# High halves of four kinds of blocks: from a VectorE cast to a second ScalarE pass over the bank

## The edit

For the blocks of down0, query, key and mix, ScalarE now reads the bank a second time and writes the f16 high half itself with the same scale and bias, and it signals after this second pass. VectorE's cast and its wait for that cast are gone; VectorE makes only the subtraction. The signals of the removed casts are dropped. The other splits (rstd, up0, up1, proj) stay as they are.

```diff
@@ ScalarE
 elif stage in ("down0", "down1", "proj"):
     for m in range(lo, hi):
         f = keep(stage, t, m)
         o = product_of(act, stage, t, m)
-        act.activation(f, o[:, 0:N], ACT.Identity, bias=bias(...), scale=INV).then_inc(S[stage + "_out"], 1)
+        own = bias(col, "proj" if stage == "proj" else "ff2", m)
+        a = act.activation(f, o[:, 0:N], ACT.Identity, bias=own, scale=INV)
+        if stage == "down0":
+            a = act.activation(x_h[:, c, m, :], o[:, 0:N], ACT.Identity, bias=own, scale=INV)
+        a.then_inc(S[stage + "_out"], 1)
 elif stage == "query_key":
     for n in range(lo, hi):
         f = keep(stage, t, n)
         o = product_of(act, stage, t, n)
-        act.activation(f, o[:, 0:N], ACT.Identity, bias=qk_bias[:, n:n + 1], scale=INV).then_inc(S["query_key_out"], 1)
+        act.activation(f, o[:, 0:N], ACT.Identity, bias=qk_bias[:, n:n + 1], scale=INV)
+        act.activation((q_h if n < M else k_h)[:, c, n % M, :], o[:, 0:N], ACT.Identity, bias=qk_bias[:, n:n + 1],
+                       scale=INV).then_inc(S["query_key_out"], 1)
 elif stage == "mix":
...
+        act.activation(f, o[:, 0:N], ACT.Identity, bias=bias(col, "qkv", 2 * M + m), scale=INV * INV)
+        act.activation(x_h[:, c, m, :], o[:, 0:N], ACT.Identity, bias=bias(col, "qkv", 2 * M + m), scale=INV * INV
                        ).then_inc(S["mix_out"], 1)
@@ VectorE
+def low(src, high, to, name):
+    dve.tensor_tensor(to, src, high, ALU.subtract).then_inc(S[name], 1)
 def split(src, high, to, hi_name, lo_name, t, n=0):
     dve.tensor_copy(high, src).then_inc(S[hi_name], 1)
     dve.wait_ge(S[hi_name], at(hi_name, t, n))
-    dve.tensor_tensor(low, src, high, ALU.subtract).then_inc(S[lo_name], 1)
+    low(src, high, to, lo_name)
@@ down0, and in the same way query, key and mix
-    split(kept(stage, t, m), x_h[:, c, m, :], x_l[:, c, m, :], "down0_hi", "down0_lo", t, m)
+    low(kept(stage, t, m), x_h[:, c, m, :], x_l[:, c, m, :], "down0_lo")
```

More of the change, by code:

```diff
@@ L168 @@
     "residual": M, "x0_hi": 1, "x0_lo": 1, "up0_out": MH, "up0_hi": MH // 2, "up0_lo": MH // 2, "up0_lo_odd": MH // 2, "down0_out": M,
-    "down0_hi": M, "down0_lo": M, "query_key_out": 2 * M, "q_hi": M, "q_lo": M, "k_hi": M, "k_lo": M, "v_hi": VALUES,
+    "down0_lo": M, "query_key_out": 2 * M, "q_lo": M, "k_lo": M, "v_hi": VALUES,
     "value_out": VALUES, "score_top": QUADS, "score_out": QUADS, "prob_exp": QUADS, "prob_sum": QUADS,
-    "prob_rec": QUADS, "prob_out": QUADS, "turn_hi": QUADS, "turn_out": QUADS, "mix_out": M, "mix_hi": M,
+    "prob_rec": QUADS, "prob_out": QUADS, "turn_hi": QUADS, "turn_out": QUADS, "mix_out": M,
     "mix_lo": M, "proj_out": M, "attended": M, "x1_hi": M, "x1_lo": M, "up1_out": MH, "up1_hi": MH // 2,
@@ L763, in _ @@
                                 o = product_of(act, stage, t, m)
-                                act.activation(f, o[:, 0:N], ACT.Identity, bias=bias(col, "proj" if stage == "proj" else "ff2", m),
-                                               scale=INV).then_inc(S[stage + "_out"], 1)
+                                own = bias(col, "proj" if stage == "proj" else "ff2", m)
[3 more added lines that the diff above has]
+                                a.then_inc(S[stage + "_out"], 1)
                         elif stage == "query_key":
@@ L791, in _ @@
                                 o = product_of(act, stage, t, m)
-                                act.activation(f, o[:, 0:N], ACT.Identity, bias=bias(col, "qkv", 2 * M + m), scale=INV * INV
+                                act.activation(f, o[:, 0:N], ACT.Identity, bias=bias(col, "qkv", 2 * M + m), scale=INV * INV)
+                                act.activation(x_h[:, c, m, :], o[:, 0:N], ACT.Identity, bias=bias(col, "qkv", 2 * M + m), scale=INV * INV
                                                ).then_inc(S["mix_out"], 1)
@@ L854, in kept, with split @@
                         return full[:, plan_full[stage, t, n][0], :]
-                    def split(src, high, low, hi_name, lo_name, t, n=0):
+                    def low(src, high, to, name):
+                        dve.tensor_tensor(to, src, high, ALU.subtract).then_inc(S[name], 1)
+                    def split(src, high, to, hi_name, lo_name, t, n=0):
                         dve.tensor_copy(high, src).then_inc(S[hi_name], 1)
                         dve.wait_ge(S[hi_name], at(hi_name, t, n))
-                        dve.tensor_tensor(low, src, high, ALU.subtract).then_inc(S[lo_name], 1)
+                        low(src, high, to, lo_name)
                     dve.wait_ge(bias_sum, 1)
@@ L901, in _ @@
                                 if n < M:
-                                    split(f, q_h[:, c, n, :], q_l[:, c, n, :], "q_hi", "q_lo", t, n)
+                                    low(f, q_h[:, c, n, :], q_l[:, c, n, :], "q_lo")
                                 else:
-                                    split(f, k_h[:, c, n - M, :], k_l[:, c, n - M, :], "k_hi", "k_lo", t, n - M)
+                                    low(f, k_h[:, c, n - M, :], k_l[:, c, n - M, :], "k_lo")
                         elif stage == "value":
@@ L938, in _ @@
                                 dve.wait_ge(S["mix_out"], at("mix_out", t, m))
-                                split(kept(stage, t, m), x_h[:, c, m, :], x_l[:, c, m, :], "mix_hi", "mix_lo", t, m)
+                                low(kept(stage, t, m), x_h[:, c, m, :], x_l[:, c, m, :], "mix_lo")
                         elif stage == "proj":
```

## The program it belongs to

```python
h = patches @ conv_w.T + conv_b                  # 9216 tokens x 256
h = layer_norm(h, ln_w, ln_b) + positions
identity = h
h = ffn(h)                                       # "up0", gelu, "down0"
h = windowed_attention(h) + identity             # "query_key", "value", "score", "turn", "mix", "proj"
h = ffn(h) + h                                   # "up1", "down1"
h = concat([cls_token, h])                       # 577 per image
h = h + minGRU(minGRU(layernorm(h)))             # two recurrent layers over the tokens
h = h + top2_of_6_experts(layernorm(h))          # three linear layers per expert
```

## The kernel as it stood

| | before |
|---|---|
| median of 3 runs | 2584.09 us |
| profiled execution, its own time | 2582.43 us |
| span of the trace | 2580.7 us |
| PE (matmul) busy | 2147.6 us, 83% |
| DVE (VectorE) busy | 1743.8 us, 68% |
| ACT (ScalarE) busy | 1386.1 us, 54% |
| POOL (GpSimd) busy | 968.0 us, 38% |
| mean granted TensorE clock | 0.912 |
| 120 to 2065 us of the span, about the main stage: PE / DVE / ACT / POOL busy | 1655.23 / 1405.83 / 1077.27 / 719.01 of 1945 us |
| PE waits for POOL before the means of the layernorms (L673) | 101.4 us in 27 waits |
| PE waits for POOL before the variances (L677) | 31.2 us in 14 waits |

### Profiler output for the unedited kernel

How to read it: one execution, slowest core, us unless ns; L and a number is a source line. 1 busy time by engine, 2 the same in 40 slices (tenths; PEclk the granted TensorE clock), 3 DMA queues, 4 the chain that set the end, 5 groups by cost and what they waited for, 6 DMA issues and landing times. The chain is left out here.

```text
span 2580.7 us, 54617 instructions
## 1 busy us (share of the span) xinstructions
PE 2147.6 (83%) x20464; PEld 1464.7 (57%) x20464; DVE 1743.8 (68%) x3841; ACT 1386.1 (54%) x2556; POOL 968.0 (38%) x930
## 2 busy tenths in 40 slices
PE   2989797997979989798897989979874199999933
PEld 1656565665656656565565656656543177777722
DVE  3658769587685867858688695876854566666523
ACT  2556555555555555555565555555543266666600
POOL 4133333433334343433433334333233433433444
PEclk9999898998989989899898999989896599999955
DMA  4000101001010010100101010010001444444288
GB/s 154 2 23 23 38 25 39 32 20 38 25 45 26 20 38 25 47 24 20 38 30 46 25 38 32 20 38 7 26 7 37 157 127 132 136 135 129 93 215 230
DMA packets 75014, 152.43 MB, mean 59 GB/s; under 512 B 9292, under 2 KB 50552, under 8 KB 71304
## 3 DMA queue, kind: packets, MB, share of 16 engines
q1 hardware_dynamic: 59720, 107.83, 13.6%
q0 software_dynamic: 15040, 41.11, 4.6%
HBM read 88.39 MB, written 60.51 MB: 58 GB/s over the span
## 5 line engine op out<-in xcount | busy, mean ns | idle before, releaser
L256 PE MATMUL bank<-x_h,wah 128*128 128x384 f16 x1056 | 355.1, 336 | 1.0 <-DVE x_l L860 1.0
L257 PE MATMUL bank<-x_l,wah 128*128 128x384 f16 x1056 | 354.6, 336 | 0.0
L258 PE MATMUL bank<-x_h,wal 128*128 128x384 f16 x1056 | 353.7, 335 | 0.0
L511 POOL TENSOR_TENSOR hid_l<-full,hid_h 128x384 f16<-128x384 f32 x192 | 180.6, 941 | 357.4 <-ACT hid_h L758 357.4
L256 PE MATMUL bank<-hid_h,wah 128*128 128x384 f16 x768 | 258.7, 337 | 19.4 <-issue 18.7
L257 PE MATMUL bank<-hid_l,wah 128*128 128x384 f16 x768 | 259.2, 338 | 0.0
L258 PE MATMUL bank<-hid_h,wal 128*128 128x384 f16 x768 | 258.5, 337 | 0.0
L1198 POOL DMA_INDIRECT chosen_rows<-ey,goes_to x156 | 155.4, 996 | 255.0 <-DVE eshare L1359 193.5
L756 ACT ACTIVATE full<-bank,col 128x384 f32<-128x384 f32 x384 | 218.5, 585 | 54.9 <-PE bank L258 53.1
L858 DVE CAST hid_h<-full 128x384 f16<-128x384 f32 x192 | 123.7, 644 | 168.1 <-ACT full L756 166.2
L502 POOL TENSOR_TENSOR pat_l<-raw,pat_h 128x2304 f16<-128x2304 f32 x24 | 109.2, 4551 | 224.3 <-ACT pat_h L751 223.2
(11 more groups left out here) (281 smaller groups left out, 6576.5 us busy)
## 6 DMA issues: line engine op xcount, KB each, us to landing
raw<-patches SPq DMA_DIRECT2D x24, 1152.0 KB, 5.2
xs<-sorted_rows SPq DMA_DIRECT2D x78, 258.0 KB, 2.8
yt<-chosen_rows SPq DMA_DIRECT2D x32, 576.0 KB, 5.3
residual_dram<-hin SPq DMA_DIRECT2D x24, 384.0 KB, 2.8
eres<-residual_dram SPq DMA_DIRECT2D x24, 384.0 KB
out<-ob SPq DMA_DIRECT2D x16, 289.0 KB, 4.8
staged<-layer_weights SPq DMA_DIRECT2D x6, 768.0 KB, 6.2
out<-ob SPq DMA_DIRECT2D x16, 288.0 KB, 4.9
```

What stands on the lines that cost most here:

```text
L256: pe.matmul(o, wh, xh, start=(k == 0), stop=False)
L257: pe.matmul(o, wh, xl, start=False, stop=False)
L258: mm = pe.matmul(o, wl, xh, start=False, stop=(k == len(terms) - 1))
L511: pool.tensor_tensor(hid_l[:, k % CH, m, :], full[:, plan_full[stage, k, m][0], :], hid_h[:, k % CH, m, :], ALU.subtract).then_inc(S[stage ...
```

## Timing with the edit

New time over old: 1.0074, so slower.

The changed kernel takes 2603.08 us, the median of 4 runs (2598.56 to 2605.45), against 2583.59 us of the kernel before (4 runs): a ratio of 1.0074, with a 95% interval of 1.0054 to 1.0094. It is 19.5 us slower, outside the forecast range. The profiled execution took 2605.45 us, its span is 2603.6 us, and the mean granted clock is 0.906 where it was 0.912.

A forecast was written before the change was run, and what follows sets the result against it. TensorE sets the pace but waits, with VectorE saturated around the second tile's query and key blocks; 11 to 14 us over twelve pairs plus about 4 us gives 2584 - 16 = 2568 us, range 2548 to 2588.

The forecast's parts named there:

- VectorE works without a gap ahead of the second tile's scores: Stretch around the second tile's query and key blocks: VectorE is saturated and stands behind TensorE's waits; the change acts there.
- a second ScalarE pass costs about 0.5 us: ScalarE, 192 added passes: three in a row took 1.60 us, so about 98 us added, most falling into idle time.
- the scores would start about 1.2 us earlier: Second tile's scores: ScalarE done at about 1219.0, last subtraction near 1219.5, against a scores start of 1220.84 before.
- The work behind follows some 0.9 us earlier: Work after the second tile's scores: 0.9 us earlier, with twelve pairs of tiles 11 to 14 us saved.
- 4 us for the first tile: First tile's query and key blocks and the casts that ran against GpSimd: about 4 us more saved.
- sentence for the other side: ScalarE's full queue: second passes push patch cast, exponentials and recurrent activations back half a microsecond each; about 2600 us; slower 0.13.
- a quarter of the added 98 us: ScalarE's added passes: this share lands on the path, while little of VectorE's time was on it; about 2600 us.
- the strongest rival: ScalarE carries too much, each added pass costs; 6/16 of 19.5 us for 72 of 192 passes; no separate chance given.
- the mean of 615 ns which the forecast counted on: VectorE's k_h casts running against GpSimd, 615 ns in the mean; part of the about 4 us more to be saved.

## Review

### Why the prediction was wrong

**What was right.** The forecast said that VectorE works without a gap ahead of the second tile's scores, that a second ScalarE pass costs about 0.5 us, and that the scores would start about 1.2 us earlier, with ScalarE instead of VectorE setting that time. The passes follow each other at 0.46 us, ScalarE's wait of 1.53 us for one of the four float32 slots is gone, the last low half of the key now waits for ScalarE, and the scores start 1.67 us earlier in the pair that was read.

**The step that failed.** The forecast then said "The work behind follows some 0.9 us earlier", made 11 to 14 us of that over twelve pairs of tiles, and with 4 us for the first tile came to 16 us. It took VectorE's own queue for all that lies between the scores and the next layernorm mean. In truth that stretch ends on another chain: ScalarE's patch cast, GpSimd's subtraction `pat_l` of 4.55 us, VectorE's softmax normalisation, the residual sum `hin`, GpSimd's half sum, TensorE's mean. VectorE starts the normalisation while `pat_l` runs, and it is done only 0.42 us after `pat_l` ends, in both kernels. The six blocks just ahead of the patch cast (two of the first tile's mixing, four of the second tile's query and key) now cost ScalarE twelve passes instead of six, so the cast starts 0.47 us later, counted from the pair's first mean. The normalisation started 1.38 us earlier and took 3.00 us in place of 1.15. TensorE was early, waited 8.36 us instead of 6.23 for the second layernorm mean of the pair, and made it 0.47 us later than before, not 0.9 us earlier. The forecast had named the push on the patch cast in its sentence for the other side, at about 2600 us, with a chance of 0.13 for slower. The push came at the size it gave, half a microsecond. But it had not followed the cast to what waits for it; its 2600 us came from a quarter of the added 98 us of ScalarE's time, and that this lies near the measured 2603 us is luck.

**The main cause** is this hold: GpSimd's patch subtraction, placed later by the added passes, blocks VectorE's normalisation and with it the mean. With that subtraction cut to half its columns the changed kernel went from 0.74% above the kernel before to 0.17% below it, while the same cut left the kernel before where it was (ratio 0.9999). With the patch cast moved forward in ScalarE's order and the subtraction started right behind the key's last low half, all work kept, it took 0.9988 of the time before (0.9975 to 1.0002). Both keep all 192 second passes and took away more than 20 us, so a heavier ScalarE, the strongest rival, does not make the loss by itself. It is not free of cost everywhere, as the sums by stretch below show.

**The rule behind the hold.** The Trainium skill, SBUF — State Buffer, section "Who interferes with whom", says that a VectorE instruction with two SBUF inputs contends with a GpSimd instruction that reads SBUF. The trace agrees: the normalisation reads two tiles of SBUF and took 3.00 us in place of 0.56, while the reductions next to it, with one SBUF input, kept their 0.54 us during `pat_l`. By the same section a cast can be held as well. The trace agrees: in the first tile's stretch eleven of the key's casts took 1.50 us in place of 0.35, each under another GpSimd subtraction of 1.64 us, and that is the mean of 615 ns which the forecast counted on. It expected the change to free this time. The hold passed to the next instruction instead: the subtraction for the key's low half now takes 1.22 us there in place of 0.56. First the kernel before, then the changed one:

```profile
1181.34 1.50 DVE L858 CAST k_h<-full 128x384 f16<-128x384 f32 x1 [1.44 <-ACT full L770]
```

```profile
1196.13 1.22 DVE L864 TENSOR_TENSOR k_l<-full,k_h 128x384 f16<-128x384 f32 x1 [1.91 <-ACT k_h L774]
```

**How the 20 us are made up.** In the profiled pair of executions TensorE's main stage grew by 20.3 us: the waits before the means and the softmax's transposes rose by 27.5 us, those before the scores and the mixing fell by 12.8 us, with small changes in the others 14.1 us net. The other 6.1 us are busy time at a lower clock. By place it reads as follows. The four means of a pair of tiles cut it into four stretches; each line sums one of them over the ten pairs in the middle of the stage, in us, from TensorE's timeline. "Short" is the kernel with GpSimd's patch subtraction cut to half its columns, "moved" the one with the patch cast moved forward.

| stretch of the pair | before | changed | before, short | changed, short | changed, moved |
|---|---|---|---|---|---|
| from the first mean to the second, which the hold delays | 635.4 | 644.4 | 629.9 | 620.2 | 618.1 |
| from the second mean to the third | 377.3 | 386.4 | 382.1 | 390.1 | 386.4 |
| from the third to the fourth | 463.5 | 463.5 | 463.5 | 463.5 | 463.5 |
| from the fourth to the next pair's first | 93.7 | 96.2 | 93.7 | 96.1 | 96.2 |

With the full subtraction in its place the change costs 9.0 us in the first stretch: 0.4 to 0.9 us in nine pairs and 2.7 us in one, at a lower clock. With the short one it saves 9.7 us there. So the hold is worth some 19 us, nearly the whole difference. The other two stretches cost 9.2 and 2.5 us, and they cost much the same with the hold all but gone (8.0 and 2.4 us). Those 10 to 12 us are what uses up the gain of the first stretch, so that even with the short subtraction the change is worth only 2.6 us, not 16. The forecast had no term for them.

The second stretch is a matter of the clock: its idle time did not grow, its busy time did by 9.4 us over the ten pairs. This is that stretch in two pairs before (busy time of PE, PEld, DVE, ACT, POOL, then the granted clock),

```profile
1387.09:1424.95 37.86, 33.79 (x339) 22.49 (x339) 25.93 (x72) 18.15 (x33) 17.27 (x19) 0.86 0.11 37
1230.56:1268.18 37.62, 33.56 (x339) 22.39 (x339) 26.13 (x72) 18.07 (x33) 17.08 (x19) 0.86 0.11 38
```

and after:

```profile
1402.67:1442.74 40.07, 36.00 (x339) 24.08 (x339) 25.12 (x70) 19.09 (x35) 17.30 (x19) 0.80 0.10 36
1245.51:1282.64 37.13, 33.04 (x338) 22.22 (x339) 26.25 (x70) 18.67 (x35) 17.14 (x19) 0.88 0.11 38
```

In five of the ten pairs the changed kernel is like the first line, with a mean granted clock of 0.80 or 0.81 instead of 0.86 and some 2.2 us more for the same matmuls; in the others it is as fast as before or a little faster. In the kernel before no pair is like that. Neither the longer wait nor the hold makes it: with second passes for the six blocks alone the waits before the means were as long (120.3 us) and two pairs were slow, and there were still four such pairs with the patch cast moved and the hold gone, and five with the short subtraction, where the normalisation took 0.82 us. What decides in which pairs the clock is low for longer stays open, and with it the exact share of the loss that is the clock's. Thirty matmuls put into the wait before the second mean, in both kernels, took 69 and 66 us of half-clock time out of their main stages and left them 18.9 us apart.

The last stretch grew by 0.25 us in each pair, and it did so in every run with second passes for the other ten blocks of a pair, but not where only the six blocks had them. In the pair read, GpSimd's half sum took 1.11 us before and 1.35 us after. Before, it started ahead of VectorE's subtraction, which then took longer; now that subtraction starts 0.06 us ahead of it. First the kernel before, then the changed one:

```profile
1165.63 1.11 POOL L532 TENSOR_TENSOR half<-hin 128x384 f32<-128x384 f32 x1
1165.92 1.23 DVE L860 TENSOR_TENSOR x_l<-full,x_h 128x384 f16<-128x384 f32 x1
```

```profile
1179.87 1.35 POOL L532 TENSOR_TENSOR half<-hin 128x384 f32<-128x384 f32 x1
1179.81 0.56 DVE L864 TENSOR_TENSOR x_l<-full,x_h 128x384 f16<-128x384 f32 x1 [1.04 <-ACT x_h L767]
```

**The other rest.** With VectorE's cast put back for the six blocks ahead of the patch cast, and the second passes of the other ten blocks of each pair kept, 7 to 8 us of the loss stayed, in the profiled execution all in three pairs, though TensorE waited less before the means (84.7 us) than in the kernel before (101.4 us); its busy time in the main stage was 22.7 us higher. Shorter waits were paid back in matmuls at the lower clock (261 us of the stage at the half clock instead of 230), as in the kernel before with the short subtraction, where 8.9 us less idle came with 7.7 us more busy. The three pairs are every third one, those in which the first mean waits 1.4 us instead of 0.9; why they lose was not settled.

### What to carry to other kernels

Before an engine's saved time is summed, follow the next long wait back to its last releaser, and look at what else stands in the queue that takes over the work: here a patch cast of another tile, 2 us behind, was pushed back, and it fed the GpSimd instruction that held VectorE. Where the same instruction has different durations (0.56, 1.15, 1.66 us for the normalisation here), look for what holds it: here its end was set by GpSimd, and starting it earlier gained nothing. Taking away the held instruction need not free the time either, if the next one reads two operands as well. Moving the long GpSimd instruction into a place where VectorE reads at most one operand from SBUF was worth as much as the whole loss.

### What the runs showed of the hardware

- The hold was complete in this pair: whether VectorE's normalisation began 2.58 us or 0.73 us before the end of GpSimd's subtraction, it ended 0.42 us after that end. It goes both ways: a VectorE subtraction that started 0.06 us ahead of GpSimd's half sum made that take 1.35 us instead of 1.11.
- Half-clock time can be nearly free: with the filled wait 69 us less of it in the kernel before changed the time by 0.13%. Yet one pair with a granted clock of 0.80 instead of 0.86 took 2.2 us more between two means. The likely difference is whether TensorE has work of its own in that time; no run here tests that by itself.
- Less idle time did not become less time one for one: the runs with 8.9 and 12.6 us less idle in the main stage had 7.7 and 22.7 us more busy time.
